# The last pair's softmax sums inverted and applied on VectorE in place, with the path from attention to the expert tiles in a new order

### Which function is being tuned?

```python
# per layer: B=8, Nq=512, D=256; context 1024 x 192; 8 heads of 64
x = x + tanh(g_xattn) * xattn(layernorm(x), ctx)
x = x + tanh(g_ffn) * moe(layernorm(x))

def xattn(x, context):
    q, k, v = heads of x @ Wq, context @ Wk, context @ Wv
    attn = softmax(einsum('bihd,bjhd->bhij', q, k) * SCALE, axis=-1)
    return einsum('bhij,bjhd->bihd', attn, v).reshape(B, Nq, 512) @ Wo + bo

def moe(xf):                       # 8 experts, 512 hidden, top 2
    scores = softmax(xf @ gate_w.T)
    topk_w, topk_idx = top_k(scores, 2);  topk_w /= topk_w.sum(-1) + 1e-20
    comb = zeros(T, 8) with topk_w at topk_idx
    h  = relu(einsum('td,efd->tef', xf, w1) + b1)
    eo = einsum('tef,egf->teg', h, w2) + b2
    y  = einsum('te,teg->tg', comb, eo)
    return y + relu(xf @ ws1.T + bs1) @ ws2.T + bs2
```

### What does the change do?

The last pair's sums are no longer sent through DRAM. VectorE inverts the even head's sums straight from PSUM into `denp` instead of copying them, and once attention is over it inverts the odd head's sums in two halves of 256 columns and multiplies `oT` by each half itself; the output product waits for the half that it reads. SyncE now issues the loads of six expert weights and of the biases from the end of attention on, where ScalarE issued them behind the return of the inverses. On TensorE two shared products come before the output product instead of four products and two second products, and the transposes, the gate and the ranks move between the second products of the first element; ScalarE's and VectorE's splits of the weights, ReLUs and additions are put in an order that goes with it, with the first four weight subtractions each ahead of one residual addition.

```diff
--- before.py
+++ after.py
@@ -59,7 +59,7 @@
 STORED = BATCH - EARLY
 ORDER = (5, 6, 7, 0, 1, 2, 3, 4)
 FIRST_W2 = 2
-SPLIT = (8, 10)
+SPLIT = (6, 10)
 YROWS = TOKENS + P
 
 
@@ -275,6 +275,7 @@
         wq_hi_ok, wq_lo_ok, xt_hi_ok = sem("wq_hi_ok"), sem("wq_lo_ok"), sem("xt_hi_ok")
         v_full, v_sb, xt_full, xt_sb = sem("v_full"), sem("v_sb"), sem("xt_full"), sem("xt_sb")
         out_full, x1_sb = sem("out_full"), sem("x1_sb")
+        half_sb = sem("half_sb")
         o_sb, den_sb, o_norm, v_init = sem("o_sb"), sem("den_sb"), sem("o_norm"), sem("v_init")
         dens_in, rdens_ok, rdens_out, rden_in = sem("dens_in"), sem("rdens_ok"), sem("rdens_out"), sem("rden_in")
         stat, ln_var, ln_rstd, ln_shift, xn_ok, xres_ok = (
@@ -449,7 +450,17 @@
                 spread_sums(b, PAIRS - 2)
                 if b < BATCH - 2:
                     x_load(b + 2)
-            spread_sums(BATCH - 1, PAIRS - 1)
+            sp.wait_ge(pv_done, BATCH * STEPS)
+            sp.wait_ge(rden_in, 32 * (BATCH * PAIRS - 1))
+            for i in range(FIRST_W2, E):
+                sp.dma_start(w2_raw[:, i, :].rearrange("p (c n) -> p c n", n=D), w2T[i].rearrange("(c p) n -> p c n", p=P)
+                             ).then_inc(w_in2[1], 16)
+            sp.dma_start(b1r[:], b1.rearrange("e f -> (e f)").partition_broadcast(P)
+                         .rearrange("p (e f) -> p e f", f=FF)).then_inc(bias_in, 16)
+            sp.dma_start(b2r[:], b2.rearrange("e d -> (e d)").partition_broadcast(P)
+                         .rearrange("p (e d) -> p e d", d=D)).then_inc(bias_in, 16)
+            sp.wait_ge(out_full, BATCH * TT)
+            sp.dma_start(tgbs2[:], bs2.partition_broadcast(P)).then_inc(bias_in, 16)
             xn2_store(BATCH - 1)
             xn2T_store(BATCH - 1)
             load_shared(2)
@@ -605,10 +616,7 @@
             nc.gpsimd.iota(pads_i, pattern=[[0, 3], [1, P]], base=TOKENS, channel_multiplier=0).then_inc(ids_const, 1)
             for b in range(BATCH):
                 element(b, b == 0, b == BATCH - 1)
-            for n in range(2 * TT - 2):
-                scatter(BATCH - 2, n)
-            norm_pair(BATCH - 1, PAIRS - 1)
-            for n in range(2 * TT - 2, 2 * TT):
+            for n in range(2 * TT):
                 scatter(BATCH - 2, n)
             rstd2_of(BATCH - 1)
             for n in range(2 * TT):
@@ -789,7 +797,7 @@
                                   ).then_inc(w_in2[0], 16)
                 else:
                     act.dma_start(raw.rearrange("p (c n) -> p c n", n=D), w2T[i - E].rearrange("(c p) n -> p c n", p=P)
-                                  ).then_inc(w_in2[i >= E + FIRST_W2], 16)
+                                  ).then_inc(w_in2[0], 16)
 
             def gate_exp(b):
                 act.wait_ge(g_z, b + 1)
@@ -829,37 +837,29 @@
                 nc.scalar.activation(hT[:, f, :], psF1[f % F1B][:], ACT.Relu, bias=bs1c[:, f:f + 1]).then_inc(h_sb, 1)
 
             act.wait_ge(pv_done, BATCH * STEPS)
-            for f in range(FC):
-                hidden(0, f)
+            hidden(0, 0)
+            hidden(0, 1)
 
             def high(i):
                 nc.scalar.copy(piece(i, w1_hi, w2_hi), piece(i, w1_raw, w2_raw)).then_inc(split_hi, 1)
 
             act.wait_ge(w_in2[0], 16 * (E + FIRST_W2))
-            for i in range(E + 1):
+            for i in range(E):
                 high(i)
-            act.wait_ge(rden_in, 32 * BATCH * PAIRS)
-            for i in range(E + FIRST_W2, 2 * E):
-                load_weights(i)
-            act.dma_start(b1r[:], b1.rearrange("e f -> (e f)").partition_broadcast(P)
-                          .rearrange("p (e f) -> p e f", f=FF)).then_inc(bias_in, 16)
-            act.dma_start(b2r[:], b2.rearrange("e d -> (e d)").partition_broadcast(P)
-                          .rearrange("p (e d) -> p e d", d=D)).then_inc(bias_in, 16)
-            act.wait_ge(out_full, BATCH * TT)
-            act.dma_start(tgbs2[:], bs2.partition_broadcast(P)).then_inc(bias_in, 16)
-            high(E + 1)
+            hidden(0, 2)
+            hidden(0, 3)
             for t in range(TT):
                 x1_normal(BATCH - 1, t)
-            hidden(1, 0)
             for c in range(DCH):
                 turned_out(BATCH - 1, c)
-            hidden(1, 1)
             gate_exp(BATCH - 1)
-            for f in range(2, FC):
+            high(E)
+            high(E + 1)
+            act.wait_ge(w_in2[1], 16 * (E - FIRST_W2))
+            for f in range(FC):
                 hidden(1, f)
-            act.wait_ge(w_in2[1], 16 * (E - FIRST_W2))
-            high(E + 2)
-            high(E + 3)
+                if f < 2:
+                    high(E + 2 + f)
             for n in range(2, EARLY):
                 for f in range(FC):
                     hidden(n, f)
@@ -1075,7 +1075,10 @@
                 rows, sums_ = slice(DH * e, DH * e + DH), slice(DH * (1 - e), DH * (2 - e))
                 dve.wait_ge(pv_done, b * STEPS + CC * h + CC)
                 need(dve, o_norm, b * PAIRS + p)
-                nc.vector.tensor_copy(denp[rows, :], psO[h % 2][sums_, :]).then_inc(den_sb, 1)
+                if (b, p) == (BATCH - 1, PAIRS - 1):
+                    nc.vector.reciprocal(denp[rows, :], psO[h % 2][sums_, :]).then_inc(den_sb, 1)
+                else:
+                    nc.vector.tensor_copy(denp[rows, :], psO[h % 2][sums_, :]).then_inc(den_sb, 1)
 
             def sums(b, p):
 
@@ -1201,16 +1204,21 @@
             nc.vector.memset(mask[:, TT, :].bitcast(F32), 0.0).then_inc(d_const, 1)
             for b in range(BATCH):
                 element(b, b == 0, b == BATCH - 1)
-            sums_out(BATCH - 1, HEADS - 1)
-            sums(BATCH - 1, PAIRS - 1)
+            dve.wait_ge(pv_done, BATCH * STEPS)
+            dve.wait_ge(o_norm, BATCH * PAIRS - 1)
+            dve.wait_ge(o_sb, BATCH * HEADS)
+            for half in range(2):
+                cols = slice(NQ // 2 * half, NQ // 2 * half + NQ // 2)
+                nc.vector.reciprocal(denp[DH:P, cols], psO[1][0:DH, cols]).then_inc((half_sb, den_sb)[half], 1)
+                dve.wait_ge(den_sb, BATCH * HEADS - 1 + half)
+                dve.wait_ge(half_sb, 1)
+                nc.vector.tensor_tensor(oT[:, PAIRS - 1, cols], oT[:, PAIRS - 1, cols], denp[:, cols], ALU.mult
+                                        ).then_inc(o_norm, 1)
 
             def low(i):
                 dve.wait_ge(split_hi, i + 1)
                 nc.vector.tensor_tensor(piece(i, w1, w2), piece(i, w1_raw, w2_raw), piece(i, w1_hi, w2_hi).bitcast(F32),
                                         ALU.subtract).then_inc(split_lo, 1)
-
-            for i in range(SPLIT[0]):
-                low(i)
 
             def add_shared(n, t):
 
@@ -1281,22 +1289,25 @@
                 dve.wait_ge(ids_ok, 8)
                 nc.vector.tensor_copy(id_i[:], id_f[:]).then_inc(tables_ok, 1)
 
-            add_shared(0, 0)
-            add_shared(0, 1)
             for t in range(TT):
+                low(t)
                 x1_out_tiles(BATCH - 1, t)
                 x1_stats(BATCH - 1, t)
             x1_sums(BATCH - 1)
-            add_shared(0, 2)
-            add_shared(0, 3)
             x1_shift(BATCH - 1)
-            for i in range(*SPLIT):
-                low(i)
+            low(4)
+            add_shared(0, 0)
+            low(5)
+            add_shared(0, 1)
             for part in range(5):
                 route(BATCH - 1, part)
             slots_read(BATCH - 1)
             route(BATCH - 1, 5)
             slots(BATCH - 1)
+            add_shared(0, 2)
+            add_shared(0, 3)
+            for i in range(6, SPLIT[1]):
+                low(i)
             add_shared(1, 0)
             add_shared(1, 1)
             row_table()
@@ -1471,7 +1482,7 @@
                                  start=True, stop=True).then_inc(m_full, 1)
 
             def out_product(b, t):
-                pe.wait_ge(o_norm, b * PAIRS + PAIRS)
+                pe.wait_ge(o_norm, b * PAIRS + PAIRS + (b == BATCH - 1 and t >= TT // 2))
                 ps = job("out", 0, t, x1_sb, TT * b + t + 1)
                 for p in range(PAIRS):
                     last = nc.tensor.matmul(ps[:, 0:D], oT[:, p, t * P:t * P + P], wo[:, p, :],
@@ -1636,23 +1647,24 @@
 
             pe.wait_ge(ws_in, 32)
             pe.wait_ge(p_hi_ok, BATCH * STEPS)
-            for f in range(FC):
-                first_product(0, f)
+            first_product(0, 0)
+            first_product(0, 1)
+            for t in range(TT):
+                out_product(BATCH - 1, t)
+            first_product(0, 2)
+            first_product(0, 3)
             pe.wait_ge(mx_done, BATCH * HEADS * TT)
             second_product(0, 0)
+            for c in range(DCH):
+                turn(BATCH - 1, c)
             second_product(0, 1)
-            for t in range(TT):
-                out_product(BATCH - 1, t)
+            gate_product(BATCH - 1)
             second_product(0, 2)
```

(8 more changed lines are left out.)

### What does the profiler show before the change?

One profiled execution on the slowest core, in us unless ns is written; L12 is line 12 of the kernel. 1 busy time (PEld: TensorE's weight loads), 2 busy tenths in 40 slices (PEclk: granted clock), 3 DMA queues, 4 the chain that ended last, 5 costly groups with the idle time before them and its releaser, 6 DMA issues. The chain is left out here.

```text
span 1479.7 us, 22917 instructions
## 1 busy us (share of the span) xinstructions
PE 1417.1 (96%) x6661; PEld 1131.0 (76%) x6661; DVE 946.4 (64%) x1586; ACT 889.7 (60%) x1645; POOL 991.8 (67%) x865
## 2 busy tenths in 40 slices
PE   7999999999999999999999999999697999999998
PEld 5777787787778778778777777878465888888765
DVE  6766667676666767666676677665655555555455
ACT  3788678677867867886787687678522222222211
POOL 5688677678769768886976888688623755555340
PEclk8999999999999999999999999999899999999999
DMA  5112113112311311231131112116261222222191
GB/s 139 33 48 79 30 43 93 44 29 73 93 30 44 93 44 36 65 94 29 44 104 33 42 45 80 29 29 200 77 225 35 73 71 76 72 72 72 51 404 64
DMA packets 56452, 112.47 MB, mean 76 GB/s; under 512 B 19844, under 2 KB 25476, under 8 KB 56080
## 3 DMA queue, kind: packets, MB, share of 16 engines
q1 hardware_dynamic: 40048, 79.34, 18.1%
q0 software_dynamic: 8992, 18.96, 4.0%
q10 hardware_dynamic: 7296, 12.72, 2.6%
HBM read 60.60 MB, written 25.08 MB: 58 GB/s over the span
## 5 line engine op out<-in xcount | busy, mean ns | idle before, releaser
L543 POOL TENSOR_TENSOR p_lo<-probs,p_hi 128x512 fp32r<-128x512 f32 x512 | 660.5, 1307 | 215.9 <-ACT p_hi L721 212.8
L1062 DVE TENSOR_REDUCE mcol<-psMS 128x1 fp32r<-128x1024 f32 x256 | 313.0, 1223 | 135.0 <-PE psMS L1463 132.9
L719 ACT ACTIVATE probs<-bank 128x512 f32<-128x512 f32 x512 | 307.3, 600 | 128.5 <-PE bank L1491 115.2
L721 ACT ACTIVATE p_hi<-bank 128x512 fp32r<-128x512 f32 x512 | 305.9, 598 | 0.0
L1490 PE MATMUL bank<-q,k 128*128 128x512 f32 x512 | 213.3, 417 | 9.3 <-ACT p_hi L721 9.3
L1504 PE MATMUL bank<-p_hi,v_hi 128*128 128x512 f32 x512 | 202.6, 396 | 5.2 <-POOL p_lo L543 5.2
L1506 PE MATMUL bank<-p_lo,v_hi 128*128 128x512 f32 x512 | 202.4, 395 | 0.0
L1491 PE MATMUL bank<-q,k 128*128 128x512 f32 x512 | 202.4, 395 | 0.0
L1505 PE MATMUL bank<-p_hi,v_lo 128*128 128x512 f32 x512 | 200.9, 392 | 0.0
L1463 PE MATMUL psMS<-k,q 128*128 128x512 f32 (+1 forms) x512 | 160.9, 396 | 3.7 <-DVE mcol L1062 2.7
L872 ACT CAST xsT_hi<-bank 128x256 fp32r<-128x256 f32 x72 | 26.8, 372 | 203.4 <-PE bank L1672 203.4
(11 more groups left out here) (209 smaller groups left out, 2689.9 us busy)
## 6 DMA issues: line engine op xcount, KB each, us to landing
k<-k SPq DMA_DIRECT2D x64, 256.0 KB, 3.7
q<-q SPq DMA_DIRECT2D x64, 128.0 KB, 2.3
denp<-rden_dram SPq DMA_DIRECT2D x64, 128.0 KB, 2.9
w_raw<-y_dram SPq DMA_DIRECT2D x16, 512.0 KB, 14.8
xb<-in_x SPq DMA_DIRECT2D x8, 512.0 KB, 4.4
xn_dram<-xn SPq DMA_DIRECT2D x8, 512.0 KB, 3.7
xn2T_dram<-xn2T SPq DMA_DIRECT2D x8, 512.0 KB, 4.6
w_raw<-in_w1T ACTq DMA_DIRECT2D x8, 512.0 KB, 8.4
```

What stands on the lines that cost most here:

```text
L543: nc.gpsimd.tensor_tensor(p_lo[:, n % NL, :], probs[:, n % NB, :], p_hi[:, n % NP, :].bitcast(F32), ALU.subtract).then_inc(p_lo_ok, 1)
L719: nc.scalar.activation(probs[:, n % NB, :], psS[n % 2], ACT.Exp, scale=SCALE).then_inc(exp_done, 1)
L721: nc.scalar.activation(p_hi[:, n % NP, :], psS[n % 2], ACT.Exp, scale=SCALE).then_inc(p_hi_ok, 1)
L1062: nc.vector.reduce_max(mcol[:, h % 2, t:t + 1], psMS[:], AX.X).then_inc(mx_done, 1)
```

### How long did it take before?

| | before |
|---|---|
| median of 3 runs | 1480.54 us (1477.55 to 1482.21) |
| profiled execution, its own time | 1481.47 us |
| span of the profiled execution | 1479.7 us |
| TensorE busy (share of the span) | 1417.1 us (96%) |
| VectorE / ScalarE / GpSimd busy | 946.4 / 889.7 / 991.8 us |
| mean granted TensorE clock | 0.988 |

### Faster or slower?

Run time stayed within half a per cent, down by 0.46%.

| | before | after |
|---|---|---|
| median of 7 runs each | 1482.16 us (1477.55 to 1487.23) | 1476.27 us (1473.09 to 1478.13) |
| ratio of the times, 95% interval | | 0.9954 (0.9937 to 0.9972) |
| profiled execution, its span | 1479.7 us | 1471.2 us |
| end of attention (start of the first shared product) | 1054.97 us | 1055.67 us |
| first product of the first tile | 1130.28 us | 1121.12 us |

The change makes the kernel faster by 0.46% (0.28 to 0.63%), 6.8 us (4.1 to 9.3) of 1482.16. The two profiled executions lie 8.5 us apart: the stretch is 9.86 us shorter, it begins 0.70 us later, and what comes behind the first tile's product takes 350.08 us where it took 349.42. The profiled execution of the changed kernel, at 1473.09 us, was the fastest of its seven, so its 8.5 us are one sample and the ratio is the measure.

What follows compares the result with a forecast made beforehand. TensorE was taken to bound the end, from attention to the expert tiles; three losses there summed to 12.6 us, less 2.5 us of new waits, leaving about 10 us: 1470.5 us, between 1466.5 and 1476.

Steps and rivals of the forecast that it cites:

- wait of 7.48 us: TensorE before the output product: standing 7.48 us while the last pair's sums are inverted through DMA; claimed to go entirely.
- strongest way to the other side: VectorE's inversion: if 0.20 us for 8 columns were all per column, output no earlier, time about 1485 us.
- the step that failed: First 16 output products: TensorE, no longer standing, should keep its clock, regaining about 2.5 us of their 6.08 us.
- new waits: 2.5 us set against the gain: residual additions behind 1.15 us weight subtractions, two before an output bank frees; reordered ReLUs.
- The slot list: Before the first tile: slots some 14 us earlier, chain of 29.3 us ending near 1116, so the 2.61 us wait goes.
- forecast of about 10 us: Between last attention product and first tile: three losses summing to 12.6 us, less 2.5 us of new waits.
- pass one to one: Behind the expert tiles: everything follows TensorE's start of the tiles one to one.

### Why was the prediction right in its direction and too high in its size?

Forecast: 1470.5 us, 10 us less, because TensorE would no longer stand for the last pair's normalized output. Measured: 1476.27 us (median), 6.8 us less by the ratio, interval 4.1 to 9.3. The range given was 1466.5 to 1476 us: the ratio applied to the time known before, 1480.54 us, is 1473.7, and the later median lies 0.3 us above the range.

**The main cause.** The gain comes from two parts that pay only together: the output is normalized on VectorE while TensorE still has shared products to do, and VectorE then has the residual additions ahead of most of its weight subtractions. The inversion alone, in the old order, measured 0.9996 of the time before (0.9983 to 1.0009); the new order alone, with the sums still sent through DRAM, 1.0036 (1.0021 to 1.0051); both, 0.9954 (0.9937 to 0.9972). In the profiles, with the inversion alone TensorE's wait of 7.48 us for the output came back as one of 5.03 us for an output bank, since eight weight subtractions stood ahead of the residual that frees it. With the order alone TensorE ran out of work after 3.60 us and stood 13.05 us. The move of the six weight loads to SyncE was not run by itself; in the changed kernel's stretch none of TensorE's waits is for a weight.

**The wait of 7.48 us.** TensorE's wait for the last pair's normalized output was forecast to go, and it went: the first half was normalized at 1058.88, and the output product began at 1059.12 without waiting. Both halves were to be done within the first two shared products; the second was done only at 1061.12, which cost nothing, as TensorE was at the products of the first half until 1062.74.

**The price of the inversion.** The forecast's strongest way to the other side was a slow inversion, 6.4 us for 256 columns and 12.8 us for 512, if the 0.20 us of an inversion of 8 columns were all per column. It took 1.75 us and 3.36 us, 6.8 and 6.6 ns a column. That is 4.9 times the 0.69 us of the copy of 64x512 that it replaces for the even head, but TensorE did not stand for it.

**The clock, the step that failed.** The forecast let TensorE keep its clock and gave back all of the 2.5 us that the first 16 output products had lost to the lowered clock; it set new waits against the gain, one of them ahead of these products, but no clock lost behind them. In the profiled pair the 32 output products took 9.00 us after and 9.77 us before, so 0.77 us came back: the clock fell again behind the new wait of 2.04 us, and the second 16 products took 5.38 us. This is not in every execution: in a second profile of the changed kernel a wait of 1.99 us cost no clock, and the 16 took 3.69 us, while the first eight shared products, ahead of the wait, took 4.22 us where they took 3.62. With VectorE's first four weight subtractions moved behind the residual additions the wait was 0.67 us, the 16 took 3.69 us, and the whole kernel 0.9943 of the time before (0.9927 to 0.9959), which is not clear of the changed kernel's 0.9954. Why the clock fell behind one wait of 2 us and not behind the other stays open.

**The new waits.** Forecast as 2.5 us in all. They came to 1.9: the wait for the output bank grew by 1.37 us, from 0.67 to 2.04, and the reordered ReLUs cost 2.4 us of waits where they cost 1.9. Not forecast was that a wait of 1.11 us ahead of the layer norm's transposes would go.

**The slot list.** It was forecast to be there ahead of TensorE's own work, and the wait of 2.61 us to go. 0.40 us of it stayed. The slots came 12.8 us earlier, not 14, and from them to the first tile's product it took 32.96 us, not 29.3. Of these 3.6 us more, 1.3 lie in the eight scatters on GpSimd that write the list, 9.67 us in all against 8.37: the new order puts four weight subtractions of VectorE beside the first two. Another 0.8 lie between the last scatter and GpSimd's next operation (9.3 us against 8.5), 0.2 in that operation, and 1.3 in the read of the list, 3.6 us from issue to landing against 2.3. Why these DMAs took longer no run shows. The scatters:

```profile
1089.03 4.62 DVE L1220 TENSOR_TENSOR w<-w_raw,w_hi 128x1024 fp32r<-128x1024 f32 x4
...
1089.12 2.09 POOL L566 DMA_INDIRECT ids_dram<-ids,slot_i  x1 [0.47 <-issue]
...
1091.52 1.82 POOL L566 DMA_INDIRECT ids_dram<-ids,slot_i  x1 [0.30 <-issue]
...
1093.65 0.96 POOL L566 DMA_INDIRECT ids_dram<-ids,slot_i  x1 [0.30 <-issue]
```

The two scatters that run beside them took 2.09 and 1.82 us; the next took 0.96.

**The sum.** In the profiled pair 7.48 (output) + 2.21 (list) + 1.11 (transposes) + 0.77 (output products) - 1.37 (bank) - 0.5 (ReLUs) = 9.7 us, against 9.86 us by which the stretch from the end of attention to the first tile's product became shorter. So the forecast of about 10 us for this stretch held in one pair of profiles, and in part by luck: 1.7 us too much for the clock and 0.4 for the list were made up by 0.6 us less of new waits and the 1.1 us ahead of the transposes. Of the 9.86 us, 0.70 us went to attention, which ended later in the changed kernel's profile; GpSimd's multiplication of the pair before the last was already 0.67 us late there, ahead of the first new instruction of VectorE. Another 0.66 us went behind the first tile's product, where the forecast had the gain pass one to one. That leaves the 8.5 us between the two spans. The timed ratio says 6.8 us; its interval holds both, and no run separates them. The gap is the same elsewhere: for the inversion alone, the order alone, both, and both with the subtractions moved, the timed difference to the kernel before is 3.0 to 3.8 us less favourable than that of the stretches. All four stretches are set against one profile of the kernel before, so a stretch that was unusually long in that one would explain it; a second profile of that kernel, on another chip, had a longer stretch still (78.23 us), so the cause stays open. A forecast of the whole time from the ledger of one execution could not see this: a second profile of the same changed kernel moved the end of attention by 2.9 us and the stretch by 0.8.

### What carries over to other kernels?

When a wait on the critical path is removed, look at what stands next in the order of each engine that frees a buffer behind it: a wait of 7.48 us taken out alone became one of 5.03 us further on, and paid nothing that could be timed. Put the small operations that free a bank ahead of bulk work that has slack, and check that the bulk work does not then run beside a latency chain on GpSimd. The ledger of one profiled stretch shows where a few microseconds went, but how much the change is worth is told by the timed ratio: here the stretch gave 9.9 us and the ratio 6.8.

### What did the runs show of the hardware?

GpSimd's operations become longer while VectorE subtracts two SBUF tiles. The multiplication of 128x512 that normalizes the pair took 3.49 us in the kernel before, where VectorE was at its weight subtractions until 1072.86, and 1.26 us in the kernel with the new order whose sums still went through DRAM, where VectorE stood waiting. In the kernel before it is the longest of 32 such multiplications, whose median is 1.29 us. In both kernels weight loads were issued within 0.1 us of its start. Its line in the kernel before:

```profile
1070.49 3.49 POOL L536 TENSOR_TENSOR oT<-oT,denp 128x512 f32<-128x512 f32 x1 [8.97 <-DMA denp<-rden_dram]
```

So, by this comparison, about 2.2 of the 7.48 us that TensorE waited before the change were neither DMA nor arithmetic. The Trainium skill (SBUF — State Buffer, Who interferes with whom) states that a VectorE instruction with two SBUF inputs contends with a GpSimd instruction that reads SBUF. These traces agree, with 3.49 and 3.31 us in two profiles against 1.26.

The scatters on GpSimd are held up as well: in the changed kernel the three issued at 1061.78, 1063.39 and 1065.38, beside weight subtractions, took 1.30, 1.68 and 1.67 us, and with those subtractions moved away the three took 0.95 to 0.96 us. The first two scatters of the last element, beside four subtractions in both kernels, took 2.09 and 1.82 us in the one and 2.10 and 1.82 in the other. The three, first in the changed kernel and then with the subtractions moved:

```profile
1061.78 1.30 POOL L566 DMA_INDIRECT ids_dram<-ids,slot_i  x1 [0.30 <-issue]
...
1063.39 1.68 POOL L566 DMA_INDIRECT ids_dram<-ids,slot_i  x1 [0.30 <-issue]
...
1065.38 1.67 POOL L566 DMA_INDIRECT ids_dram<-ids,slot_i  x1 [0.31 <-issue]
```

```profile
1061.42 0.95 POOL L566 DMA_INDIRECT ids_dram<-ids,slot_i  x1 [0.30 <-issue]
...
1062.68 0.96 POOL L566 DMA_INDIRECT ids_dram<-ids,slot_i  x1 [0.30 <-issue]
...
1063.95 0.95 POOL L566 DMA_INDIRECT ids_dram<-ids,slot_i  x1 [0.31 <-issue]
```
